# Six batches' distances stored straight into the table, and the third entry fill, the scales and the small tables moved

### Which function is being tuned?

```python
def layernorm(x): return (x - mean(x)) / sqrt(var(x) + 1e-5)       # over the last axis

def align(small, large):                # ctx (77, 256), layernorm(x) (256, 256), for each of 32 batches
    D = sqrt(max(|small|^2 + |large|^2 - 2 small @ large.T, 0))    # 77 x 256 distances
    R[i, j] = D[i, j] + min(R[i-1, j], R[i, j-1], R[i-1, j-1])     # dynamic time warping table
    path = backtrack(R)                 # argmin of (diagonal, up, left), from the last cell to the first
    out[j] = sum of small[i] over the path's cells (i, j)
    return out

def ffn(x):                             # 8192 tokens, 8 experts, 256 -> 1024 -> 256
    p = softmax(x @ Wr + br); e = argmax(p); gate = max(p)
    h = relu((layernorm(x) * ln_g + ln_b) @ W1[e] + b1[e])
    return (h @ W2[e] + b2[e]) * gate

x = x + align(ctx, layernorm(x))
x = x + ffn(layernorm(x))
```

### What was edited?

The groups that go through DRAM end with batch 25. The distances of batches 26 to 31 are stored from SBUF straight into the table's partitions, four DMAs for each batch, and SyncE waits for them before it issues the loads of the second weights. The third entry fill stands behind the last columns instead of ahead of the fourth piece's. The small tables (gains, biases, first-layer biases) are transposed and reduced in the first stage, and their reduction over partitions stands ahead of GpSimd's edges. The scales are cut in two: most stand between the third and the fourth fill, and those that need the last two experts' second weights stay in the walk at row 36.

```diff
--- before.py
+++ after.py
@@ -51,7 +51,8 @@
 ROWS = 5
 OFF = 3
 NCH = 4
-GROUPS = ((0, 16), (16, 24), (24, 28), (28, 32))
+GROUPS = ((0, 16), (16, 26))
+DIRECT = GROUPS[-1][1]
 PIECES = ((1, 24), (24, 44), (44, 64), (64, 74), (74, 84))
 TT = 2
 TR = TT * P
@@ -318,7 +319,14 @@
             def store_dist(i, q):
                 b = i * AR + q
                 sp.wait_ge(sig["dist_ready"], b + 1)
-                sp.dma_start(dist_dram[b:b + 1, :, :, :].rearrange("b k t j -> t (b k) j"), dist[:, q, :, :]).then_inc(sig[f"dist_stored{q}"], 16)
+                if b < DIRECT:
+                    sp.dma_start(dist_dram[b:b + 1, :, :, :].rearrange("b k t j -> t (b k) j"), dist[:, q, :, :]).then_inc(sig[f"dist_stored{q}"], 16)
+                else:
+                    if b == DIRECT:
+                        sp.wait_ge(sig["tables_made"], 1)
+                    for k in range(SEG):
+                        sp.dma_start(cost[32 * QUAD[k] + b:32 * QUAD[k] + b + 1, 1 + LAG * k:1 + LAG * k + T, 1:SW + 1],
+                                     dist[0:T, q, k, 1:SW + 1]).then_inc(sig[f"direct_stored{q}"], 16)
                 for first, last in GROUPS:
                     if b == min(last + 1, B - 1):
                         load_cost(first, last)
@@ -346,6 +354,8 @@
 
 
             sp.wait_ge(sig["x_logits_done"], B)
+            for u in range(AR):
+                sp.wait_ge(sig[f"direct_stored{u}"], 16 * SEG * len([b for b in range(DIRECT, B) if b % AR == u]))
             for e in reversed(range(EARLY, E)):
                 load_w2(sp, e)
 
@@ -487,6 +497,11 @@
             pipeline(pool, B - LATE, AR, [(0, residue), (0, finish_dist)], peel=B // AR)
 
 
+            pool.wait_ge(sig["mags_done"], 2)
+            gp.partition_all_reduce(mags_all[:, :], mags[:, :], P, bass.bass_isa.ReduceOp.max).then_inc(sig["mags_reduced"], 1)
+            pool.wait_ge(sig["mags_reduced"], 1)
+
+
             for s in range(LAG, STEPS):
                 pool.wait_ge(sig["scan_done"], s - 1)
                 gp.tensor_copy(cost[64:128, s + 1, 0:1], cost[0:64, s - 1, SW:SW + 1]).then_inc(sig["edge_ready"], 1)
@@ -501,8 +516,6 @@
                 .then_inc(sig["logits_scaled"], 1)
 
 
-            pool.wait_ge(sig["mags_done"], 1)
-            gp.partition_all_reduce(mags_all[:, :], mags[:, :], P, bass.bass_isa.ReduceOp.max).then_inc(sig["mags_reduced"], 1)
 
 
             for g in range(NG):
@@ -763,11 +776,22 @@
 
                 if isinstance(i, int) and i * AR + q == 0:
                     dve.wait_ge(sig["a_cleared"], 2)
+                    dve.wait_ge(sig["small_t_done"], 1)
+                    ve.tensor_copy(small_t[:, :], bank[7][:, 384:384 + N_SMALL]).then_inc(sig["small_kept"], 1)
                     dve.wait_ge(sig["wr_sum_done"], 1)
                     for u in range(2):
                         for c in range(KD):
                             ve.scalar_tensor_tensor(out=c_t[:, u, c, W0:TW], in0=bank[7][:, 0:E], scalar=-1.0 / D, in1=wr[:, c, :],
                                                     op0=ALU.mult, op1=ALU.add).then_inc(sig["wr_centred"], 1)
+
+            def small_terms(i, q):
+
+                if isinstance(i, int) and i * AR + q == 1:
+                    dve.wait_ge(sig["small_kept"], 1)
+                    ve.tensor_reduce(mags[:, 0:2], small_t[:, E * KF:N_SMALL].rearrange("p (m c) -> p m c", c=KD), AX.X, ALU.max,
+                                     apply_absolute_value=True).then_inc(sig["mags_done"], 1)
+                    ve.tensor_reduce(mags[:, 2:2 + E], small_t[:, 0:E * KF].rearrange("p (e c) -> p e c", c=KF), AX.X, ALU.max,
+                                     apply_absolute_value=True).then_inc(sig["mags_done"], 1)
 
             def normalise(i, q):
                 b, u = i * AR + q, q % 2
@@ -807,7 +831,7 @@
 
             pipeline(dve, B, AR, [(2, invert), (5, square_dist), (2, newton_square), (1, moments), (5, guard), (2, newton_product), (1, variance),
                                   (5, halve_bits), (2, newton_factor), (4, take_spread), (5, inverse_root), (2, newton_apply), (0, statistics),
-                                  (2, normalise), (2, centre_router)], peel=B // AR)
+                                  (2, normalise), (2, centre_router), (2, small_terms)], peel=B // AR)
 
             for b in range(B - LATE, B):
                 r = b % 4
@@ -816,13 +840,18 @@
                 link(ve.tensor_tensor(corr[:, r, :], d2[0:T, r, :], root2[:, r, :], ALU.subtract))
                 dve.wait_ge(sig["rsq_ready"], b + 1)
                 link(ve.tensor_tensor(corr[:, r, :], corr[:, r, :], rsq[:, r, :], ALU.mult))
-                dve.wait_ge(sig[f"dist_stored{r}"], 16 * (b // 4))
+                if b - AR < DIRECT:
+                    dve.wait_ge(sig[f"dist_stored{r}"], 16 * (b // AR))
+                else:
+                    dve.wait_ge(sig[f"direct_stored{r}"], 16 * SEG)
                 ve.tensor_tensor(dist[:, r, :, 1:SW + 1], corr[:, r, :].rearrange("p (k j) -> p k j", k=SEG),
                                  root[:, r, :].rearrange("p (k j) -> p k j", k=SEG), ALU.add).then_inc(sig["dist_ready"], 1)
 
 
             dve.wait_ge(sig["tables_made"], 1)
             dve.wait_ge(sig["cost_loaded"], 16 * SEG * len(GROUPS))
+            for u in range(AR):
+                dve.wait_ge(sig[f"direct_stored{u}"], 16 * SEG * len([b for b in range(DIRECT, B) if b % AR == u]))
             inside_rows = inside.rearrange("p (r j) -> p r j", j=S)
             ve.memset(inside, 1.0).then_inc(sig["pattern_made"], 1)
             ve.memset(half[64:P, :], -1.0).then_inc(sig["padded"], 1)
@@ -883,27 +912,20 @@
                 if n == 0:
                     dve.wait_ge(sig["const_made"], N_CONST)
                     dve.wait_ge(sig["pattern_made"], 5)
-                if 1 <= n <= 3:
+                if 1 <= n <= 2:
                     fill_entry(n - 1)
                 columns(n)
 
 
-            dve.wait_ge(sig["small_t_done"], 1)
-            link(ve.tensor_copy(small_t[:, :], bank[0][:, 0:N_SMALL]))
-            link(ve.tensor_reduce(mags[:, 0:2], small_t[:, E * KF:N_SMALL].rearrange("p (m c) -> p m c", c=KD), AX.X, ALU.max,
-                                  apply_absolute_value=True), wait=False)
-            ve.tensor_reduce(mags[:, 2:2 + E], small_t[:, 0:E * KF].rearrange("p (e c) -> p e c", c=KF), AX.X, ALU.max,
-                             apply_absolute_value=True).then_inc(sig["mags_done"], 1)
-
-            def scales():
+
+            def early_scales():
 
                 dve.wait_ge(sig["mags_reduced"], 1)
-                dve.wait_ge(sig["normed"], 3)
+                dve.wait_ge(sig["scale_made"], 2)
                 link(ve.tensor_tensor(bound[:, 0:1], mags_all[:, 0:1], mags_all[:, 1:2], ALU.add))
                 link(ve.tensor_scalar(bound[:, 0:1], bound[:, 0:1], float(D) ** 0.5, None, ALU.mult))
                 link(ve.scalar_tensor_tensor(out=bound[:, 1:1 + E], in0=w_bound[:, 0:E], scalar=bound[:, 0:1], in1=mags_all[:, 2:2 + E],
                                              op0=ALU.mult, op1=ALU.add))
-                link(power(w_scale[:, E:E + EARLY], w_bound[:, E:E + EARLY], EARLY))
                 link(power(x_h_scale[:, :], bound[:, :], 1 + E))
                 x_scale, h_scale = x_h_scale[:, 0:1], x_h_scale[:, 1:1 + E]
                 link(ve.tensor_scalar(g_s[:, :], small_t[:, E * KF:E * KF + KD], x_scale, None, ALU.mult), wait=False)
@@ -912,11 +934,18 @@
                                       h_scale.unsqueeze(2).to_broadcast([P, E, KF]), ALU.mult), wait=False)
                 link(ve.tensor_scalar(ends[:, 0, :], w_scale[:, 0:E], x_scale, None, ALU.mult))
                 link(ve.reciprocal(ends[:, 1, :], ends[:, 0, :]))
-                link(ve.tensor_tensor(ends[:, 2, :], w_scale[:, E:2 * E], h_scale, ALU.mult))
-                link(ve.reciprocal(y_scale[:, :], ends[:, 2, :]))
-                ve.tensor_tensor(relu_scale[:, :], ends[:, 1, :], h_scale, ALU.mult).then_inc(sig["scales_ready"], 1)
-
-
+                link(ve.tensor_tensor(relu_scale[:, :], ends[:, 1, :], h_scale, ALU.mult))
+
+            def late_scales():
+
+                dve.wait_ge(sig["normed"], 3)
+                link(power(w_scale[:, E:E + EARLY], w_bound[:, E:E + EARLY], EARLY))
+                link(ve.tensor_tensor(ends[:, 2, :], w_scale[:, E:2 * E], x_h_scale[:, 1:1 + E], ALU.mult))
+                ve.reciprocal(y_scale[:, :], ends[:, 2, :]).then_inc(sig["scales_ready"], 1)
+
+
+            fill_entry(NCH - 2)
+            early_scales()
             fill_entry(NCH - 1)
             dve.wait_ge(sig["entry_ready"], NCH)
 
@@ -934,7 +963,7 @@
             for i in reversed(range(1, T)):
                 walk_row(i)
                 if i == 36:
-                    scales()
+                    late_scales()
             dve.wait_ge(sig["block_kept"], NCH * SEG - 1)
             link(ve.tensor_copy(path_in[:, OFF + 1:ROWS], walk[0:32, 0, OFF + 1:ROWS]))
```

(4 more changed lines are left out.)

### What did one profiled run look like?

The page is one execution under the profiler, slowest core; times in us unless marked ns, Lnnn a source line. Parts: engine busy times, 40 slices in busy tenths (PEclk is TensorE's granted clock), DMA queues, the critical chain, the costliest instruction groups (busy, mean ns, idle before and its releaser), DMA issues.

```text
span 889.1 us, 18697 instructions
## 1 busy us (share of the span) xinstructions
PE 669.3 (75%) x5073; PEld 552.6 (62%) x5074; DVE 633.0 (71%) x1969; ACT 444.1 (50%) x1057; POOL 284.2 (32%) x434
## 2 busy tenths in 40 slices
PE   0777766004888058883099999999999999999993
PEld 0666655002333027763079898988988999899983
DVE  3799957079977877998167777776776777777752
ACT  1788858616887253433044444444444444444440
POOL 5166635056624000777502112122122222122211
PEclk9999968556999578765589999999999999999997
DMA  3475683570004005576611111111111111111100
GB/s 111 136 201 172 188 195 61 78 252 13 16 16 136 2 28 190 169 229 209 207 47 42 38 50 49 48 48 48 48 32 48 48 48 49 49 53 51 34 9 1
DMA packets 74115, 76.59 MB, mean 86 GB/s; under 512 B 25722, under 2 KB 67647, under 8 KB 73792
## 3 DMA queue, kind: packets, MB, share of 16 engines
q1 hardware_dynamic: 64928, 50.39, 21.4%
q0 software_dynamic: 6944, 17.01, 5.5%
q10 hardware_dynamic: 2176, 8.39, 2.9%
HBM read 52.64 MB, written 23.70 MB: 86 GB/s over the span
## 4 chain that ended last, share of the span: by engine, by line
PE 52%; DVE 19%; POOL 10%; issue 7%; DMA 7%; ACT 2%; SPq 1%; POOLq 0%; DVEq 0%; ACTq 0%
PE bank L1293 8%; PE bank L1294 8%; PE bank L1295 8%; PE bank L1312 8%; PE bank L1310 8%; PE bank L1311 8%; POOL sorted_rows L511 7%; DVE work L927 4%; DMA w_mem<-in_x 3%; DVE work L851 3%; PE bank L1277 2%; POOL work L492 2%; DMA dist_rows<-w_mem 2%; DMA work<-dist_rows 1%; DVE work L876 1%
## 5 line engine op out<-in xcount | busy, mean ns | idle before, releaser
L707 ACT ACTIVATE work<-bank,b_s,relu_scale 128x256 f32<-128x256 f32 x312 | 159.0, 560 | 202.8 <-PE bank L1295 199.9
L520 POOL DMA_INDIRECT out<-work x78 | 86.3, 1106 | 355.9 <-DVE work L1133 335.3
L1293 PE MATMUL bank<-work,w_mem 128*128 128x256 f16 x624 | 171.1, 274 | 1.1 <-DVE work L1106 1.1
L1294 PE MATMUL bank<-work,w_mem 128*128 128x256 f16 x624 | 171.1, 274 | 0.0
L1295 PE MATMUL bank<-work,w_mem 128*128 128x256 f16 x624 | 171.0, 274 | 0.0
L1312 PE MATMUL bank<-w_mem 128*128 x624 | 170.1, 273 | 0.0
L1311 PE MATMUL bank<-w_mem 128*128 x624 | 170.1, 273 | 0.0
L1310 PE MATMUL bank<-w_mem 128*128 x624 | 170.1, 273 | 0.0
L1116 DVE CAST w_mem<-work 128x512 f16<-128x512 f32 x156 | 66.4, 425 | 117.2 <-ACT work L707 115.9
L1118 DVE TENSOR_TENSOR w_mem<-work,w_mem 128x512 f16<-128x512 f32 x156 | 108.0, 693 | 5.4
L1211 PE MATMUL bank<-w_mem,diag 128*128 128x512 f32 x128 | 70.3, 632 | 32.2 <-issue 19.3
(11 more groups left out here) (218 smaller groups left out, 1300.6 us busy)
## 6 DMA issues: line engine op xcount, KB each, us to landing
work<-sorted_rows SPq DMA_DIRECT2D x39, 260.0 KB, 2.7
w_mem<-in_x SPq DMA_DIRECT2D x32, 256.0 KB, 3.3
w_mem<-in_L_ffn_W ACTq DMA_DIRECT2D x8, 1024.0 KB, 6.8
w_mem<-in_L_ffn_W SPq DMA_DIRECT2D x8, 1024.0 KB, 10.5
work<-in_x SPq DMA_DIRECT2D x6, 1024.0 KB, 6.7
dist_rows<-w_mem SPq DMA_DIRECT2D x32, 78.2 KB
w_mem<-in_ctx SPq DMA_DIRECT2D x32, 77.0 KB
b_all<-in_ctx SPq DMA_DIRECT2D x8, 308.0 KB
```

Source lines behind the costliest of these rows:

```text
L520: gp.indirect_dma_start(out_rows, bass.IndirectOffsetOnAxis(ap=tile_in[:, q, t, C_ID:C_ID + 1].bitcast(I32), axis=0), y_o[:, q % OUTS, t, ...
L707: last = sc.activation(h_f[:, j, (c % 2) * TR:(c % 2 + 1) * TR], bank[1 + j][:, (c % 2) * TR:(c % 2 + 1) * TR], ACT.Relu, bias=b1_s[:, bas ...
L1293: te.matmul(to, hi, x_hi[:, u, d, :], start=(d == 0), stop=False)
L1294: te.matmul(to, hi, x_lo[:, u, d, :], start=False, stop=False)
```

### What were the times without the change?

| | |
|---|---|
| median of 3 runs | 890.46 us (888.46 to 890.53) |
| profiled execution | 890.87 us, span 889.1 us |
| mean granted TensorE clock | 0.881 |
| TensorE matmul busy | 669.3 us (75%) |
| VectorE busy | 633.0 us (71%) |
| ScalarE busy | 444.1 us (50%) |
| GpSimd busy | 284.2 us (32%) |
| time on the chain that ended last | PE 52%, DVE 19%, POOL 10%, issue 7%, DMA 7% |

### What happened to the run time?

The edit saved 2.6% of the run time.

| | before | changed |
|---|---|---|
| median | 890.5 us (4 runs, 888.46 to 891.08) | 866.9 us (4 runs, 864.10 to 869.89) |
| ratio, 95% interval | 1 | 0.9741 (0.9712 to 0.9769) |
| profiled execution | 890.87 us, span 889.1 | 864.10 us, span 862.3 |
| VectorE busy | 633.0 us | 637.9 us |

What follows compares the result with a forecast made beforehand. The prediction took VectorE to wait only for transfers between first stage and table, the load of batches 16 to 25 ending last. Its sum was 890.5 - 12 - 9.5 = 869 us, with a range of 861 to 878.

Steps and rivals of the forecast that it cites:

- the wait between the first stage and the table: VectorE waits there only for transfers; without the last group's load the table was to start 12 us sooner.
- the table's end: Waits at the third and fourth entry fills, 5.41 and 3.64 us, and the small tables' half microsecond go: 9.5 us.
- the third fill's wait of 5.41 us: At the table's end, with ten rows still to do; with the fill later its transfers land behind other work: 5.4 us.
- fill and early scales: In the table's second wait: together 5.3 us, covering the 4.2 us between the last column and the last landing.
- The direct stores: Ahead of the table: they queue behind the load of batches 16 to 25 and land near 169.5 us.
- the load of batches 16 to 25: Ahead of the table: this load ends last, issued near 153 us and taking 15 us.
- the walk, routing and expert stage are unchanged and shift: Behind the table: these stages only start sooner, with no gain or loss of their own.
- The slower rival: Ahead of the table: sixteen direct stores at 1.8 us complete nearly one after another, kernel about 897 us; slower: chance 0.03.

### Why the time came out as forecast, with one term too large and one unseen

The kernel went from 890.5 to 866.9 us. The forecast was 869 us (861 to 878): 12 us from the wait between the first stage and the table, 9.5 us from the table's end. The total fits, but it is not made of those terms, and that it fits is luck: with GpSimd's gap at the start put back, the changed kernel took 874.2 us, so the two foreseen terms gave some 17 us of the 21.5 forecast.

1. **The table's end: right, a little less than forecast.** The forecast was that the third fill's wait of 5.41 us disappears when the fill stands behind the last columns, and that fill and early scales cover the 4.2 us until the last moves land. Both waits are gone from the trace. From the table's start to the walk it takes 94.6 us instead of 100.5, and the walk 45.7 instead of 48.0, 8.1 us in all instead of 9.5. Of the shortfall, 1.3 us is one scale instruction that took 1.44 us instead of 0.17: it ended when GpSimd's memset beside it did (252.44 to 254.24 us). With the fill and the scales alone put back in the changed kernel, it took 877.6 us, 10.7 more, with both waits back.

2. **The direct stores: the right direction, mis-sized.** The step that failed is that the load of batches 16 to 25, "issued near 153 us", "takes 15 us", and that the direct stores queued behind it land at about the same time, some 10 us behind the last distances. The load took less, 10.8 us from its issue to the end of its last packet, but the stores behind it needed 9 us more: 1162 of their 1232 packets started only after 154 us, and took 83 ns each against 18 ns ahead of the load. The load was also issued 3.6 us ahead of the last distances instead of 6, as SyncE first issued eight direct stores in 6.8 us. So load and queue took 19.7 us instead of 16.5, and the wait for the table went from 21.95 to 16.5 us: the term was 5.4 us between the two profiles, not 12. The estimate also left out SyncE's issues, 0.82 us for each of 24 stores. Neither floor goes by itself. With a fifth of the load's bytes behind batch 27 and the rest earlier, the wait was 10.4 us, but VectorE had waited 3.3 us for a direct store just ahead, 13.7 us in all. With twelve stores issued by GpSimd it was 15.1 us. With the direct stores undone in the changed kernel it took 876.6 us, 9.7 more; its profile puts 7.7 us at the table's start and 1.0 us on a wait for a store within the last batches. That wait, 1.46 us in the kernel before, stood in the rows and should have been a term.

3. **The main unseen cause: 9 us at the start of the kernel.** The forecast had "the walk, routing and expert stage are unchanged and shift", and held the first stage to be untouched. In the kernel before, GpSimd stood still for 9.26 us ahead of its first iota, at 2.3 us into the kernel, and the first stage's first transposes and roots waited for what follows. In the changed kernel the gap is 0.29 us, and TensorE's first transposes of x start at 13.86 us instead of 21.53. The profiles show such gaps wherever GpSimd turns between the partition reduction and iotas or the broadcast multiply, and the start of an execution counts as such a turn if the last one ended on the other side. The change moved the reduction ahead of the router logits' scaling, and so the kernel now ends on the side on which it begins. Two kernels show it: one iota behind the reduction made the unchanged kernel 9.3 us faster (881.7 us, ratio 0.9908, 0.9877 to 0.9938), with the first iota at 2.59 us; one more reduction at the end made the changed kernel 7.3 us slower (874.2 us), with the first iota at 10.83 us. A MODIFY_POOL_CONFIG instruction stands at each turn and at the start; what exactly is loaded behind it no row here names.
   The Trainium skill, "GPSIMD Engine Reference", section "Instruction dispatch", says that GpSimd's routines can be loaded at run time, and that the first call to a freshly loaded one pays about 6 us with no instruction in the profile. The reduction's gaps of 5.7 to 6.0 us agree; those of 8.5 to 9.3 us ahead of the first iota and of 8.71 us ahead of the reduction in the kernel before are longer, and the measurement decides.

4. **The sum.** Between the two profiled executions, 26.8 us: 9.0 at the first iota, 5.4 in the wait for the table, 5.85 from table to walk and 2.25 in the walk make 22.5; 2.85 in the first stage and 1.5 behind the walk are within what these stages scatter by (6.6 and 3.2 us over eight profiles). Of the 2.85, 1.46 is the wait for a store among the last batches; against it stand 1.3 us at the start, where GpSimd's memsets held VectorE's step ahead of the first root until 11.0 us in the changed kernel. The medians differ by 23.6 us.

5. **The slower rival** was that the small direct stores complete nearly one after another, with the table's start near 197 us, 38 us behind the last distances. The wait was 16.5 us. The last landing was 5.9 us behind the start of its issue, and 2.6 us where the large load was not ahead, with issues 0.82 us apart: the stores don't complete one after another.

The measured outcome, 23.6 us, has three causes of like size, and the two foreseen ones together are the main cause: the waits of the table's end (8.1 us between the profiles, 10.7 us when put back) and the wait for the table that the direct stores shorten (5.4 us and the 1.5 us ahead of it, 9.7 us when put back). GpSimd's start gap (9.0 us at the first iota, 7.7 us at the first transposes of x, 9.3 and 7.3 us by the two kernels) is the third and was not foreseen. Which of the three is largest the scatter leaves open. A total that fits can be two errors that cancel: 12 us forecast for 5.4, and 9 us not forecast at all.

### What carries over to other kernels?

Look at the first instructions of every engine in the profile, too: a gap of "issue" ahead of a GpSimd instruction can be due to what the previous execution left there, and one cheap instruction of the first kind at the end, where GpSimd is idle, removes it. When a transfer is replaced by many small ones, price the issues (count times the spacing in the rows) and ask which large transfer is still queued ahead of them; each sets a floor to the wait, here some 14 and 15 us. When a wait shrinks, look for it a little earlier on the same engine before you count the gain. Fill a wait with work that is needed anyway, and check that no memset of GpSimd runs beside it.

### What did the runs show of the hardware?

- GpSimd paid 5.7 to 9.3 us at each turn between the partition reduction and iotas, also from one execution to the next, and nothing that the profile's views list stands in that time. Ahead of the broadcast multiply behind a reduction it stood still for 7.1 to 11.8 us, part of which may be another wait.
- A VectorE instruction on 9 columns took 1.44 us instead of 0.17 while a memset of 2048 columns ran on GpSimd; it ended at 254.28 us, the memset at 254.24. At the start of the changed kernel one on 2 columns took 6.29 us instead of 0.17 beside a run of memsets, the last of 5460 columns, and ended at 11.00 us, the last memset at 10.97. Not every instruction is held: two of 0.15 and 0.23 us beside the first of these memsets were not drawn out.
- Of 1232 packets of 256 bytes issued behind forty packets of 20 KB, 1162 started only when the last of these was under way, and then took 83 ns each on average instead of 18.
